# Dispatch scatters paced by the steps of the shared expert's loop

### What does this kernel compute?

```python
x = x + tanh(g_xattn[0]) * xattn(layernorm(x), ctx_1024, ...)   # 16 heads of 16, context of 154
x = x + tanh(g_ffn[0]) * ffn(layernorm(x), ...)

def ffn(x, router_w, expert_bias, shared_w1, shared_w2, shared_w3, routed_w1, routed_w2, routed_w3):
    # swiglu(x, w1, w2, w3) = silu(x @ w1) * (x @ w2) @ w3
    shared_out = swiglu(x, shared_w1, shared_w2, shared_w3)       # 256 -> 1024 -> 256
    scores = sigmoid(x @ router_w)                                # 16 experts
    top_idx = top_k(scores + expert_bias, 2)
    gates = scores at top_idx, else 0
    routed_out = sum over 16 experts e of swiglu(x, w1[e], w2[e], w3[e]) * gates[:, e]   # 256 -> 256 -> 256
    return shared_out + routed_out
```

### Which lines change?

Each pair of scatters (rows and slot_home) now waits for a value of h_done. The pairs of chunks 0 to 5 are released one per step of the next chunk's loop. Those of chunks 6 and 7 share the last chunk's steps, two per step: the last two pairs wait for h_done of 64, the last step of all.

```diff
-                def place(c, i, j):
+                def place(c, i, j, pace):
 
 
                     after(pool, rows_placed[i], j * N_SCATTER)
...
                     for t in range(CHUNK_TILES):
                         for k in range(TOPK):
+                            pool.wait_ge(h_done, pace(t * TOPK + k))
+                            pool.sem_inc(pool_holds, 1)
                             at_slot = bass.IndirectOffsetOnAxis(ap=idx[i][:, t, k:k + 1], axis=0)
                             pool.indirect_dma_start(out=x_rows, out_offset=at_slot, in_=rows[i][:, t, :],
                                                     in_offset=None).then_inc(rows_placed[i], 16)
...
-                place(0, 0, 0)
-                place(1, 1, 0)
-                with pool.Fori(1, NCH // 2) as j:
+                place(0, 0, 0, lambda n: HT + n + 1)
+                place(1, 1, 0, lambda n: 2 * HT + n + 1)
+                with pool.Fori(1, NCH // 2 - 1) as j:
                     for i in range(2):
-                        place(j * 2 + i, i, j)
+                        place(j * 2 + i, i, j, lambda n: (j * 2 + i + 1) * HT + n + 1)
+                place(NCH - 2, 0, NCH // 2 - 1, lambda n: (NCH - 1) * HT + n // 2 + 1)
+                place(NCH - 1, 1, NCH // 2 - 1, lambda n: (NCH - 1) * HT + (HT + n) // 2 + 1)
```

### What did one profiled run look like?

The page is one execution under the profiler, slowest core; times in us unless marked ns, Lnnn a source line. Parts: engine busy times, 40 slices in busy tenths (PEclk is TensorE's granted clock), DMA queues, the critical chain, the costliest instruction groups (busy, mean ns, idle before and its releaser), DMA issues.

```text
span 1076.1 us, 15461 instructions
## 1 busy us (share of the span) xinstructions
PE 847.1 (79%) x4180; PEld 639.4 (59%) x4181; DVE 543.3 (50%) x1333; ACT 321.8 (30%) x608; POOL 283.4 (26%) x357
## 2 busy tenths in 40 slices
PE   5469889889889848839659938988947999999930
PEld 4136556556555536728548817866836888888820
DVE  3376657758758464504214302422375555555537
ACT  2015435445444533203113202312361222222200
POOL 3010101101101100560730370055061444444420
PEclk9868989999989978959769957998888999999975
DMA  7782853553552419621100210021161323333359
GB/s 134 187 225 59 235 142 103 133 139 106 132 141 89 139 40 331 118 79 59 54 25 19 83 49 24 0 98 39 51 90 50 98 97 97 97 97 97 97 165 333
DMA packets 123665, 117.09 MB, mean 109 GB/s; under 512 B 47855, under 2 KB 105319, under 8 KB 123623
## 3 DMA queue, kind: packets, MB, share of 16 engines
q1 hardware_dynamic: 114663, 97.67, 33.3%
q0 software_dynamic: 8960, 18.92, 5.2%
HBM read 57.06 MB, written 45.95 MB: 96 GB/s over the span
## 4 chain that ended last, share of the span: by engine, by line
PE 46%; issue 8%; DVE 4%; DMA 2%; SPq 1%; ACT 1%; DVEq 0%; POOL 0%; POOLq 0%; ACTq 0%
PE bank L1492 12%; PE bank L1493 12%; PE bank L1494 12%; PE bank L1565 6%; DVE w_lo L1411 2%; PE bank L1542 2%; PE bank L1558 2%; DMA w<-y_rows 1%; DVE x_sb L1400 1%; DVE x_sb L1475 1%; DMA y_rows<-ys,tile_home 0%; SPq L1148 0%; DMA xT<-xn2T_cols 0%; DVEq L1475 0%; ACT act_s L1260 0%
## 5 line engine op out<-in xcount | busy, mean ns | idle before, releaser
L1373 DVE TENSOR_TENSOR act_s<-act_s,bank 128x512 f32<-128x512 f32 x64 | 44.0, 687 | 203.5 <-ACT act_s L1260 156.7
L742 DVE TENSOR_REDUCE mx<-S 128x2 f32<-128x320 f32 x256 | 110.2, 481 | 26.2 <-PE S L905 26.1
L1221 POOL DMA_INDIRECT y_rows<-ys,tile_home x80 | 79.0, 987 | 133.7 <-DMA y_rows<-ys,tile_home 98.7
L1492 PE MATMUL bank<-xT_hi,s_hi 128*128 128x512 f32 x256 | 106.1, 414 | 9.9 <-issue 8.8
L1493 PE MATMUL bank<-xT_lo,s_hi 128*128 128x512 f32 x256 | 105.8, 413 | 9.8 <-issue 9.8
L1494 PE MATMUL bank<-xT_hi,s_lo 128*128 128x512 f32 x256 | 105.0, 410 | 7.5 <-issue 7.4
L558 ACT ACTIVATE probs<-S 128x512 f32<-128x512 f32 x160 | 91.9, 602 | 56.0 <-PE S L916 46.0
L1260 ACT ACTIVATE act_s<-bank 128x512 f32<-128x512 f32 x64 | 38.2, 598 | 231.8 <-remote 131.4
L1201 POOL DMA_INDIRECT slots_x<-w,idx x64 | 62.9, 982 | 162.2 <-DMA w<-xn_rows 140.8
L905 PE MATMUL S<-k_max,q_st 96*128 96x320 f32 x256 | 77.4, 368 | 24.8 <-DMA k_max<-stacks 18.8
L1492 PE MATMUL bank<-s_hi,act_hi 128*128 128x256 f32 x256 | 75.8, 296 | 25.7 <-issue 23.5
(11 more groups left out here) (161 smaller groups left out, 1628.3 us busy)
## 6 DMA issues: line engine op xcount, KB each, us to landing
slots_x<-zeros SPq DMA_DIRECT2D x8, 1280.0 KB, 5.5
xs<-slots_x SPq DMA_DIRECT2D x80, 128.0 KB
q_st<-qh SPq DMA_DIRECT2D x128, 64.0 KB, 2.5
w<-y_rows SPq DMA_DIRECT2D x16, 512.0 KB, 8.2
w<-in_L_ffn_routed_w_dram SPq DMA_DIRECT2D x4, 1792.0 KB, 16.6
x_sb<-in_x_dram SPq DMA_DIRECT2D x4, 1024.0 KB, 7.8
q_st<-ql SPq DMA_DIRECT2D x64, 64.0 KB, 2.0
xn_rows<-xn2c SPq DMA_DIRECT2D x8, 512.0 KB, 2.7
```

The source lines that it names most:

```text
L742: v.reduce_max(mx[:, t, :, p], S[banks[kind, u]][:, 0:2 * KP].rearrange("p (k i) -> p i k", i=2), AX).then_inc(sa_read, 1)
L1221: pool.indirect_dma_start(out=y_rows, out_offset=bass.IndirectOffsetOnAxis(ap=tile_home[i][:], axis=0), in_=ys[i][:], in_offset=None).then ...
L1492: mm(out_, lhs_hi, rhs_hi, start=start, stop=False)
```

### How long did it take before?

| | us |
|---|---|
| Time, median of 3 | 970.8 |
| Span of the profiled execution | 1076.1 |
| PE busy | 847.1 (79%) |
| POOL busy | 283.4 (26%) |
| "issue" in the chain that ended last | 8% of the span |
| Mean granted TensorE clock | 0.884 |

### Faster or slower?

Run time went up by 2.8%.

The changed kernel takes 998.55 us (median of 4, 996.82 to 1001.43) against 970.74 us: a ratio of 1.0285, 95% interval 1.0261 to 1.0309, that is 25 to 30 us more. The direction was forecast; the size (982 us) was not.

The account below looks back on a forecast made before the run. TensorE was taken to set the pace over the shared expert's loop, with the scatters' late end delaying the routed experts: 970.8 + 14 (tail) + 2 (GpSimd lag) - 5 (stalls returned) = 982 us, range 962 to 991.

Parts of the forecast that it names:

- The path behind the last scatter: After the loop's last step: scatters, landing, early w12 load, then splits; splits and routed experts start about 14 us later.
- Landing and load: Behind the last scatter: landing 5.5 us, then the early w12 load's issue 2.0 us and its landing 3.7 us.
- The wait for step 64: Loop's end: the last step releases two pairs, four scatters taking 5.1 us; chain 16.3 us after it against 1.9 before.
- GpSimd's lag: Last chunk: sixteen scatter pairs need 40.5 us of GpSimd against 33 of TensorE, adding up to 7 us; sum takes 2.
- The burst stalls: Shared expert's loop: about 97 us lost, mostly profile-only, 5 us allowed; rival returns 30 us, 955 us (0.19 faster).

### Why the prediction got the side right and the size wrong

The main cause of the loss: the change releases the last 32 scatters only at the end of step 57 and later, GpSimd needs 48.1 us for them (652.19 to 700.28) while TensorE needs 29.0 us from the first of them to step 64 (681.17), and the load of the first experts' weights, whose buffer the scatters read from, must wait until the last one has landed. ScalarE can't begin to split the experts' weights before that load. In the kernel before, the same 32 scatters took 47.3 us, but they began 61.3 us ahead of step 64, and the splits began 1.9 us behind that step; in the changed kernel they began 30.3 us behind it. These 28.4 us account for the 27.8 us by which the time grew. With the pairs released at six steps a chunk, the last of them at step 56, the kernel took 968.3 us, the time of the kernel before within its interval (ratio 0.9960 to 1.0002): the waits as such cost nothing that can be measured.

- **The path behind the last scatter: right.** The prediction said that the scatters' end, their landing, the load of the first experts' weights and the splits would follow each other behind the last step. The trace shows that chain, and ScalarE's wait of 28.33 us on the load. Splitting the 14 experts that don't need the late load first brought the first routed product forward by 18.6 us, and the time down to 989.8 us; part was lost again, because TensorE then waited 5.7 us for slots whose load was held back by the same scatters.

- **Landing and load: right.** The prediction had 5.5 us for the landing of the last scatter and 5.7 us for the early load. Measured: 5.4 and 5.8 us. The scatter's own row ends 5.4 us before the queue that waits for it goes on. The Trainium skill says why such a row can't be taken for the transfer: by "Perfetto Trace Analysis", section "DMA Instruction — SWDGE (GPSIMD)", a software DMA's interval in the profile ends when the descriptors are written, not when the data has moved; the trace agrees, with those 5.4 us.

- **The wait for step 64: right alone, but it did not set the end.** The prediction took the last four scatters to be released by the last step, and with landing and load priced that at 14 us. With only those four held, in the kernel before, the splits began 14.5 us later and the kernel took 982.8 us, 12 us more (8 to 14 by the interval). In the changed kernel, however, these four began 14.4 us after step 64, straight behind the scatters before them: GpSimd reached the wait when it was long met.

- **GpSimd's lag: the step that failed.** The prediction saw that sixteen pairs need 40.5 us on GpSimd in the last chunk and set 33 us of TensorE against them, a lag that "can add up to 7 us", of which the sum took 2, beside 5.1 us for the last four scatters. So it allowed 7.1 us from step 64 to the end of the last scatter; it was 19.1 us. Three things were short. The first pair is released by the end of the chunk's first step, so seven steps are left, 29.0 us from that pair on, not eight. The 32 scatters took 48.1 us: 40.5 at 1.265 us each, 5.7 for one scatter that comes late in every trace (last section), 1.9 for slower ones and the change of chunk. And the shortfall was treated as a chance and mostly dropped, although it followed from the two figures set side by side: GpSimd does its scatters one after another, so if they need more time than is left, they end late. With all waits inside the last chunk replaced by one for step 56, just ahead of it, the last scatter still ended 17.5 us behind step 64 and the kernel took 995.0 us: the time that GpSimd needs, not the waits inside the chunk, set the end.

- **The burst stalls: right to distrust, still overpaid.** In the one profiled execution of the kernel before, TensorE lost about 97 us during the bursts. The prediction argued from the span (1076.1 us) and the time (970.8 us) that most of it belonged to that execution and not to the timed kernel, and allowed 5 us of gain. That reading was right, and there was nothing to give back at all: profiled again, the kernel had a span of 970.3 us, and 339 matmuls in 60 us of bursts at a granted clock of 1.0, as many as with paced scatters. So profiling does not bring the stalls each time either. The stalled trace also made the slack look large: the prediction read that the last scatter ended about 33 us ahead of step 64, where the trace without stalls has 14.1 us. What stalled TensorE in that one execution stays open; no run showed it again.

Corrected by these two terms, the lag and the gain, the sum is 982 + 12.0 + 5 = 999 us, against 998.55 us.

### What carries over to other kernels?

Before work of one engine is tied to another's steps, add up what it needs from each release point to the deadline behind it: GpSimd, given 29 us for 48 us of scatters, ended 19 us late, and taking its waits away inside that stretch hardly helped. Look for who waits on the last piece, here a load into the buffer that the scatters read from, and let the paced work end ahead of that, not at the end of the loop. When a profiled span is a tenth above the measured time, take a second profile before believing a stall in it.

### What did the runs show of the hardware that was not expected?

The second scatter of the last chunk, the 114th of the 128, starts late in all seven traces: 5.2 to 7.3 us behind the scatter before it, where the others follow at about 1.27 us in an unwaited run. It happens in bursts and paced, in a loop and in straight code, whether step 64 is near or long off (in the kernel before, 33 us off), and the program has no wait between the two. The changed kernel's row names TensorE as what ended those 5.97 us, but step 64 is done at about the same time, and the wait is more likely a coincidence: the kernel with its last two chunks released together has a gap of 5.59 us that ends 1.2 us ahead of that step, and its row names nothing. It was there in the first profile as well (6.29 us idle), off the path and without cost. What causes it stays open: no run was made for it.

The scatters cost TensorE nothing that shows in any trace but the first: 339 to 341 matmuls in 60 us with 33 or 34 operations on GpSimd in bursts, and 339 with the scatters paced, the rate of the undisturbed stretch of the first trace (226 in 40 us).
